# Second product of an expert layer on tiles of three batches: two matmuls of 192 columns in place of one of 384

**Profiler page.** One profiled execution on the slowest core, in us unless ns is written; L12 is line 12 of the kernel. 1 busy time (PEld: TensorE's weight loads), 2 busy tenths in 40 slices (PEclk: granted clock), 3 DMA queues, 4 the chain that ended last, 5 costly groups with the idle time before them and its releaser, 6 DMA issues.

```text
span 2597.7 us, 56259 instructions
## 1 busy us (share of the span) xinstructions
PE 2545.3 (98%) x17912; PEld 2395.8 (92%) x17912; DVE 1968.5 (76%) x3235; ACT 1537.4 (59%) x2892; POOL 416.0 (16%) x580
## 2 busy tenths in 40 slices
PE   5999999999999999999999999999999999999998
PEld 4899999999999999999999999999999989999997
DVE  6888888888888887888888888877888864544554
ACT  3566566666666666666666666666666654443554
POOL 3322322222222222222222200000000000000000
PEclk9999999999999999999999999999999999999999
DMA  6766676667676667677667666555555564433554
GB/s 212 264 230 234 232 252 242 228 235 238 228 258 236 228 231 241 234 243 254 220 232 248 233 211 210 173 194 203 188 207 207 177 209 127 123 123 120 157 174 137
DMA packets 273517, 545.11 MB, mean 210 GB/s; under 512 B 69169, under 2 KB 74417, under 8 KB 273329
## 3 DMA queue, kind: packets, MB, share of 16 engines
q1 hardware_dynamic: 251808, 476.98, 54.9%
q0 software_dynamic: 21504, 67.13, 7.2%
q10 hardware_dynamic: 144, 0.28, 0.0%
HBM read 472.95 MB, written 71.30 MB: 210 GB/s over the span
## 4 chain that ended last, share of the span: by engine, by line
PE 93%; DVE 3%; issue 2%; ACT 1%; DMA 1%; SPq 0%; DVEq 0%; ACTq 0%
PE y_ps L597 9%; PE y_ps L599 9%; PE y_ps L598 9%; PE up_ps L597 8%; PE up_ps L599 7%; PE up_ps L598 7%; PE gate_ps L597 6%; PE gate_ps L598 6%; PE gate_ps L599 6%; PE pair_ps L597 6%; PE pair_ps L599 6%; PE pair_ps L598 6%; PE o_ps L597 2%; PE o_ps L599 2%; PE o_ps L598 2%
## 5 line engine op out<-in xcount | busy, mean ns | idle before, releaser
L1164 DVE TENSOR_TENSOR w_lo<-w_raw,w_hi 128x1792 fp32r<-128x1792 f32 (+1 forms) x281 | 515.0, 1833 | 154.0 <-ACT w_hi L837 150.1
L837 ACT ACTIVATE w_hi<-w_raw 128x1792 fp32r<-128x1792 f32 (+1 forms) x281 | 428.5, 1525 | 36.1 <-DMA w_bias<-we_dram 35.7
L597 PE MATMUL y_ps<-hid_hi,d_hi 128*128 128x512 f32 (+2 forms) x1120 | 422.3, 377 | 4.5 <-DVE hid_lo L1164 4.3
L599 PE MATMUL y_ps<-hid_hi,d_lo 128*128 128x512 f32 (+2 forms) x1120 | 420.7, 376 | 0.0
L598 PE MATMUL y_ps<-hid_lo,d_hi 128*128 128x512 f32 (+2 forms) x1120 | 420.1, 375 | 0.0
L597 PE MATMUL up_ps<-x_hi,w_hi 128*128 128x256 f32 (+2 forms) x1328 | 384.7, 290 | 14.7 <-DVE x_lo L1164 11.9
L599 PE MATMUL up_ps<-x_hi,w_lo 128*128 128x256 f32 (+2 forms) x1328 | 383.7, 289 | 0.0
L598 PE MATMUL up_ps<-x_lo,w_hi 128*128 128x256 f32 (+2 forms) x1328 | 383.5, 289 | 0.0
L597 PE MATMUL gate_ps<-x_hi,w_hi 128*128 128x256 f32 (+2 forms) x1120 | 324.4, 290 | 0.2 <-DVE gate L1421 0.2
L598 PE MATMUL gate_ps<-x_lo,w_hi 128*128 128x256 f32 (+2 forms) x1120 | 324.5, 290 | 0.0
L599 PE MATMUL gate_ps<-x_hi,w_lo 128*128 128x256 f32 (+2 forms) x1120 | 324.1, 289 | 0.0
(11 more groups left out here) (209 smaller groups left out, 6151.9 us busy)
## 6 DMA issues: line engine op xcount, KB each, us to landing
w_raw<-we_dram SPq DMA_DIRECT2D x433, 256.0 KB, 3.0
w_raw<-sums SPq DMA_DIRECT2D x208, 512.0 KB, 4.0
w_raw<-we_dram SPq DMA_DIRECT2D x208, 384.0 KB, 4.4
x_raw<-xt_dram SPq DMA_DIRECT2D x132, 256.5 KB
made<-we_dram POOLq DMA_DIRECT2D x64, 512.0 KB, 4.8
sums<-made POOLq DMA_DIRECT2D x256, 128.0 KB, 3.6
out<-late SPq DMA_DIRECT2D x128, 256.0 KB, 2.4
w_hi<-layer SPq DMA_DIRECT2D x105, 256.0 KB, 4.2
```

Of the source, the lines that this page charges most:

```text
L597: nc.tensor.matmul(ps, left_hi, right_hi, start=start, stop=False, skip_group_check=more)
L599: return nc.tensor.matmul(ps, left_lo, right_hi, start=False, stop=stop, skip_group_check=more)
L837: nc.scalar.activation(out, raw, ACT.Copy).then_inc(done, 1)
L1164: nc.vector.tensor_tensor(out, raw, hi, ALU.subtract).then_inc(done, 1)
```

**Starting point.**

- time before, median of 3 runs: 2597.93 us (2596.06 to 2601.48)
- the profiled execution: its own time: 2599.54 us
- the profiled execution: its span, first to last instruction: 2597.7 us
- PE busy: 2545.3 us, 98% of the span
- PEld busy: 2395.8 us, 92%
- DVE busy: 1968.5 us, 76%
- ACT busy: 1537.4 us, 59%
- mean granted TensorE clock: 0.998

**Computes.**

```python
expert = jnp.argmax(opcode_onehot, axis=-1)
up = jnp.einsum('bsd,bhd->bsh', x, wu) + bu[:, None, :]
gate = jnp.einsum('bsd,bhd->bsh', x, wg) + bg[:, None, :]
hidden = jax.nn.silu(up) * gate                          # 1024 hidden features
x = x + jnp.einsum('bsh,bdh->bsd', hidden, wd) + bd[:, None, :]   # "Down"
# then
out = jnp.einsum('btc,oc->bto', x, W_base) + b_base
h = jnp.einsum('btc,erc->bter', x, As)
lora = jnp.einsum('bter,eor,be->bto', h, Bs, w)
x = x + out + lora * 2.0
```

**Modification.** In `down`, a tile of three batches (n = 3) takes its columns in two steps of 192; every other tile still takes one step of n·128. The `start` flag stands at the first step alone, and `down_ok` is raised by the last matmul of the second step. The last argument (`n == 3`) is the flag that turns off a check of the program builder.

```diff
@@ -654,10 +654,14 @@
                     pe.wait_ge(y_f_ok, DC * t)
                     if back is None and n < G:
                         sums_free(t)
+
+                step = n * S // 2 if n == 3 else n * S
                 for d in range(DC):
                     w = slice(d * P, (d + 1) * P)
-                    ins = product(y_ps[d][:, 0:n * S], d_hi[:, j % DRING, w], d_lo[:, j % DRING, w],
-                                  hid_hi[:, j % 2, 0:n * S], hid_lo[:, j % 2, 0:n * S], j == 0, j == NJ - 1)
+                    for at in range(0, n * S, step):
+                        x = slice(at, at + step)
+                        ins = product(y_ps[d][:, x], d_hi[:, j % DRING, w], d_lo[:, j % DRING, w], hid_hi[:, j % 2, x],
+                                      hid_lo[:, j % 2, x], j == 0 and at == 0, j == NJ - 1, n == 3)
                     if j == NJ - 1:
                         ins.then_inc(down_ok, 1)
```

**Effect.** Slower: a run takes 0.56% more time than it did.

| | before | with the change |
|---|---|---|
| median | 2598.84 us (2596.06 to 2601.48, 4 runs) | 2614.46 us (2612.35 to 2615.73, 4 runs) |
| ratio, 95% interval | | 1.0056 [1.0044, 1.0068] |
| span of the profiled execution | 2597.7 us | 2613.9 us |

A forecast was written before the change was run, and what follows sets the result against it. PE alone was taken to bound the stage of tiles of three; adding 82.2 us of load-bound matmuls and removing 67.6 us gave +14.6 us on the 2597.93 us median, forecast 2613 us, range 2605 to 2624 us.

The forecast's parts named there:

- What bounds the stage: Tiles of three batches: PE alone sets the time, busy 239.23 of 240 us; DVE and ACT have slack.
- DVE's longer wait for gate: Sign in the profile after: DVE's wait for gate grows by some 15 us over the stage.
- The term removed: Down in tiles of three: 384 matmuls of 384 columns at 0.176 us each, 67.6 us.
- The mechanism of the term added: Down's 768 matmuls of 192 columns each take the longer of columns and load, so the load: 82.2 us.
- I take 0.107, because it is the load itself, read 54 times: Length of one weight load in us, mean of PE's restarts after waits, used for each of 768 matmuls.
- starts would be 0.105 to 0.110 us apart: Sign of being right: spacing of matmul starts inside a group of Down in the profile after.
- The sum: Whole kernel: 82.2 − 67.6 = +14.6 us, bounds +8.9 and +22.9 us.
- PE's wait for `y_lo`: 1.2 us in two places; could shrink by 0.3 us at each, left out of the sum.
- B: Rival in Down: columns alone set the distance, not slower, −0.4 us, 2597.5 us; chance 0.06.
- B's other form: Down: a second set of weights held ready lets the next load start earlier; −0.4 us, within B's 0.06.
- D: Rival: extra matmuls hide in PE idle time, under 1 us in 240 there; given no chance of its own.
- C: Rival: narrow float32r matmuls in Down need four passes, +201 us, or two, +66.8 us; chance 0.12.

The follow-up runs named there:

- the run in alternating order: Kernel before, with Down's tiles of four cut into 384 and 128 columns, taken in turn instead of three of 384 then three of 128: 2723.08 us, 1.0486.
- e3c_narrow_384: Kernel before, Down of tiles of three still one matmul of 384 columns, but weights of 64 of 128 output features: 2597.26 us, 0.9998.
- e6_128_w96: Kernel before, Down of tiles of three in three pieces of 128 columns, with weights of 96 of 128 output features: 2628.20 us, 1.0121.

**Why the prediction was right, and where it was off.**

**What bounds the stage** was right: PE alone. All that was added on PE in the stage of the tiles of three came out in the time, and DVE's longer wait for gate (79.9 to 94.6 us) is the 15 us that were named.

**The term removed**, 0.176 us for a matmul of 384 columns, was right: the groups of 12 in the trace before have 2.12 us at the median, 0.1767 us each, and up and gate still have it.

**The mechanism of the term added** was right: the load starts with the matmul ahead, is about 0.11 us long, and sets the pace of narrow matmuls. The runs with narrower weights show it, and the run in alternating order shows that only one load is ahead. By the two figures the border lies near 245 columns (0.112 us / 0.456 ns), an estimate; measured are 192 columns, where the load shows, and 256, where it does not.

**Its size was off.** The step that failed is "I take 0.107, because it is the load itself, read 54 times": in a stream of bare loads the distance is 0.112 us, not 0.107. About 0.001 of these 0.005 us is rounding: with starts to 1 ns, the restarts in the trace before have 108 or 109 ns and not 107. The rest a steady stream has between one load and the next and a restart has not; what it is made of no run here tells. The text said that starts would be 0.105 to 0.110 us apart, and that missed. On 768 matmuls it is 3.6 us (0.1117 in place of 0.107): the stage became 17.9 us longer by the count of the slices, not 14.6.

**The sum came out nearer than its terms, and that is luck.** 15.6 us were measured and 14.6 forecast, but the stage alone took 17.9. Between the two traces the start of the stage came 0.7 us later and the stretch behind it was 1.8 us shorter (204.6 in place of 206.4 us), and the rest is scatter between runs. This stretch has 208.8 us in the profile of the control `e3c_narrow_384` and 203.8 us in that of `e6_128_w96`, so 1.8 us says nothing of the change. PE's wait for `y_lo` in the stage fell from 1.2 to 0.7 us, as the text allowed for and left out. The interval of the measured time, 11 to 18 us, reaches from below 14.6 to about 17.9, so the times can't tell the two apart; the distances in the trace do.

**The rivals.** B (columns alone) needed a load pace under 0.088 us; it is 0.112. B's other form, a next load that can start earlier, fell with the alternating order. D (extra matmuls hidden in idle time of PE) fell with the stage, which became longer by all that was added. C (float32r with more passes when narrow) had 0.175 or 0.35 us for 192 columns; they take 0.112 us, and 0.090 us with half-wide weights. A narrow float32r matmul here streams its columns at nearly the price per column of a wide one: 0.47 ns at 192, 0.46 at 128. The 0.12 that it was given stood on nothing but the lack of a row.

**What to carry to other kernels.**

Ask of every matmul in a stream whether its moving columns outlast one weight load (here 0.112 us, by estimate 245 columns of float32r). Splitting 512 columns into pieces of 256 was free; pieces of 192 and of 128 columns each cost a whole load. The weight-load row's duration (188 ns here) is not that length, and neither is a matmul's; the distance between two loads where the engine restarts after a wait gives it within 5%, before any narrow matmul has ever run. A wide neighbour hides one load and no more, so choose widths by the narrowest piece and not by the mean.

**What the runs showed that was not expected.**

A stream of bare loads runs at 0.112 us per load, 0.004 to 0.005 us slower than the same loads read at a restart. And 192 columns with a hidden load take 0.090 us, 0.003 us more than 192 × 0.456 ns, though nothing of the kind shows between 512 and 256 columns; on 768 matmuls that is 2 us, too little to be seen in the time of that kernel.
